# Feed-forward pass: two of three normalisations moved from VectorE to ScalarE, and the steps of the engines shifted

## What was changed

Two of the three normalisations, `a` into `xn` and `v` into `x3`, leave DVE. For each, DVE now computes `offset` = -mean x rstd (128x4), and ACT computes `rstd` x row + `offset` in four instructions of 128x128. ACT's order becomes gelu 0, a quarter of `xn`, a quarter of `x3`, gelu 1, and so on, then `xt`. The lags of the stages grow by one to two steps, and POOL's and DVE's orders within a step are new.

```diff
--- before.py
+++ after.py
@@ -1593,10 +1593,12 @@
         stats = [sb(f"stats{i}", [P, 2, TB, 6]) for i in range(3)]
         mv = [sb(f"mv{i}", [P, 2, TB, 2]) for i in range(3)]
         shifted, rstd = [sb(f"shifted{i}", [P, 2, TB]) for i in range(3)], [sb(f"rstd{i}", [P, 2, TB]) for i in range(3)]
+        offset = [sb(f"offset{i}", [P, 2, TB]) for i in range(3)]
         p_t, p_h, p_f, p_z = ps("p_t", [P, 512]), ps("p_h", [P, 2, 512]), ps("p_f", [P, 512]), ps("p_z", [P, 2, 512])
         a_in, x_in = ([sem(f"{n}{s}") for s in range(4)] for n in ("a_in", "x_in"))
         u_stored = [sem(f"u_stored{s}") for s in range(2)]
         stats_done, aggr_done, shift_done, rstd_done = ([sem(f"{n}{i}") for i in range(3)] for n in ("stats_done", "aggr_done", "shift_done", "rstd_done"))
+        offset_done = [sem(f"offset_done{i}") for i in range(3)]
         tiled, xn_done, turned, xt_ready, h_done, gelu_done, f_done, yt_done = (
             sem(n) for n in ("tiled", "xn_done", "turned", "xt_ready", "h_done", "gelu_done", "f_done", "yt_done"))
         z_turned, zn_done, zg_done, xplus_done, v_done, x3_done = (
@@ -1620,7 +1622,7 @@
                 sp.wait_ge(x3_done, b + 1)
                 sp.dma_start(block_rows(store, b), x3[:, s % 2, :].rearrange("p (j c) -> p j c", j=TB)).then_inc(u_stored[s % 2], 16)
 
-            steps(sp, [(0, load), (6, store_x3)])
+            steps(sp, [(0, load), (7, store_x3)])
             for s in range(2):
                 sp.wait_ge(u_stored[s], 16 * len(range(s, NODE_BLOCKS, 2)))
 
@@ -1643,7 +1645,7 @@
                 pool.tensor_tensor(xplus[:, s % 2, :], xb[:, s, :], b2_block[:, :], ALU.add).then_inc(xplus_done, 1)
 
             pool.wait_ge(tiled, 2 * TB)
-            steps(pool, [(1, x_plus_b2), (0, rstd_of(0, xn_done)), (2, rstd_of(1, zn_done)), (2, rstd_of(2, x3_done))])
+            steps(pool, [(4, rstd_of(1, zn_done)), (0, rstd_of(0, xn_done)), (3, x_plus_b2), (4, rstd_of(2, x3_done))])
 
         @block.vector
         def _(dve):
@@ -1671,14 +1673,17 @@
                                             ALU.subtract, ALU.mult)
                 ins.then_inc(done, 1)
 
+            def find_offset(i, used):
+                def find(b, s, turn):
+                    dve.wait_ge(rstd_done[i], b + 1)
+                    if later(b):
+                        dve.wait_ge(used, b - 1)
+                    dve.scalar_tensor_tensor(offset[i][:, s % 2, :], mv[i][:, s % 2, :, 0], -1.0, rstd[i][:, s % 2, :], ALU.mult, ALU.mult).then_inc(offset_done[i], 1)
+                return find
+
             def stage_a1(b, s, turn):
                 dve.wait_ge(a_in[s], turn * 16 + 16)
                 statistics(0, b, s, a[:, s], xn_done)
-
-            def stage_a2(b, s, turn):
-                if later(b):
-                    dve.wait_ge(turned, b - 1)
-                normalise(0, b, s, xn[:, s % 2], a[:, s], xn_done)
 
             def stage_a3(b, s, turn):
                 dve.wait_ge(f_done, b + 1)
@@ -1706,12 +1711,7 @@
                 dve.wait_ge(v_done, b + 1)
                 statistics(2, b, s, v[:, s % 2], x3_done)
 
-            def stage_b3(b, s, turn):
-                if later(b):
-                    dve.wait_ge(u_stored[s % 2], turn * 32 + s // 2 * 16)
-                normalise(2, b, s, x3[:, s % 2], v[:, s % 2], x3_done)
-
-            steps(dve, [(0, stage_a1), (3, stage_b3), (2, stage_b1), (0, stage_a2), (2, stage_b2), (1, stage_a3)])
+            steps(dve, [(4, stage_b1), (0, stage_a1), (5, find_offset(2, x3_done)), (4, stage_b2), (1, find_offset(0, xn_done)), (3, stage_a3)])
 
         @block.tensor
         def _(pe):
@@ -1747,7 +1747,7 @@
                     ins = pe.transpose(p_z[:, s % 2, j * D:(j + 1) * D], yt[:, s % 2, j * P:(j + 1) * P], k.ident[:, :])
                 ins.then_inc(z_turned, 1)
 
-            steps(pe, [(1, ffn), (0, turn_in), (1, turn_z)])
+            steps(pe, [(3, ffn), (2, turn_in), (3, turn_z)])
 
         @block.scalar
         def _(act):
@@ -1757,14 +1757,44 @@
                     act.wait_ge(yt_done, b - 1)
                 act.activation(xt[:, s % 2, :], p_t[:, :], ACT.Identity, scale=k.col_of("g1"), bias=k.col_of("b1")).then_inc(xt_ready, 1)
 
-            def gelus(b, s, turn):
-                for c in range(4):
+            def gelu(c):
+                def piece(b, s, turn):
                     act.wait_ge(h_done, b * 4 + (c + 1))
                     if later(b, 1):
                         act.wait_ge(f_done, b)
                     act.activation(hidden[:, c, :], p_h[:, c % 2, :], ACT.Gelu, bias=k.col_of(f"bf1_{c}")).then_inc(gelu_done, 1)
-
-            steps(act, [(1, gelus), (0, take_x)])
+                return piece
+
+            def normal_x(j):
+                def piece(b, s, turn):
+                    cols = slice(j * D, (j + 1) * D)
+                    if j == 0:
+                        act.wait_ge(offset_done[0], b + 1)
+                        if later(b):
+                            act.wait_ge(turned, b - 1)
+                    ins = act.activation(xn[:, s % 2, cols], a[:, s, cols], ACT.Identity,
+                                         bias=offset[0][:, s % 2, j:j + 1], scale=rstd[0][:, s % 2, j:j + 1])
+                    if j == TB - 1:
+                        ins.then_inc(xn_done, 1)
+                return piece
+
+            def normal_out(j):
+                def piece(b, s, turn):
+                    cols = slice(j * D, (j + 1) * D)
+                    if j == 0:
+                        act.wait_ge(offset_done[2], b + 1)
+                        if later(b):
+                            act.wait_ge(u_stored[s % 2], turn * 32 + s // 2 * 16)
+                    ins = act.activation(x3[:, s % 2, cols], v[:, s % 2, cols], ACT.Identity,
+                                         bias=offset[2][:, s % 2, j:j + 1], scale=rstd[2][:, s % 2, j:j + 1])
+                    if j == TB - 1:
+                        ins.then_inc(x3_done, 1)
+                return piece
+
+            pieces = []
+            for c in range(4):
+                pieces += [(3, gelu(c)), (1, normal_x(c)), (5, normal_out(c))]
+            steps(act, pieces + [(2, take_x)])
 
         block.__exit__(None, None, None)
 
```

## What the kernel has to compute

```python
    def _L2_gnn_ref(x, edge_index, Wq, Wk, Wv, Wo, bo, Wf1, bf1, Wf2, bf2, g1, b1, g2, b2):
        ...
        x1 = _layernorm(residual + attn, g1, b1)
        ffn = jax.nn.gelu(x1 @ Wf1 + bf1, approximate=False) @ Wf2 + bf2
        return _layernorm(x1 + ffn, g2, b2)
    ...
    x = _layernorm(x + _L2_gnn_ref(x, edge_index, ...), axis=-1)
```

## Where the time went without the edit

| quantity | value |
|---|---|
| time, median of 3 runs | 7681.77 us (7681.42 to 7689.55) |
| the profiled execution's own time | 7697.23 us |
| span of the profiled execution | 7695.4 us |
| busy over the whole span | PE 4335.7, DVE 4864.8, ACT 2389.3, POOL 5106.7 us |
| feed-forward pass: first and last start of the transposes into `p_z` | 4817.4 and 5827.0 us, so 10.41 us a block (1009.6 / 97) |
| `rstd` on POOL (L1636), mean of one | 1010 ns |
| gelu (L1765), mean of one | 687 ns |
| `offset` of another pass (L1506, 128x4), median of one | 129 to 152 ns |

### Profiler output for the unedited kernel

One profiled execution on the slowest core, in us unless ns is written; L12 is line 12 of the kernel. 1 busy time (PEld: TensorE's weight loads), 2 busy tenths in 40 slices (PEclk: granted clock), 3 DMA queues, 4 the chain that ended last, 5 costly groups with the idle time before them and its releaser, 6 DMA issues. The chain is left out here.

```text
span 7695.4 us, 90800 instructions
## 1 busy us (share of the span) xinstructions
PE 4335.7 (56%) x16323; PEld 2501.4 (33%) x16323; DVE 4864.8 (63%) x13585; ACT 2389.3 (31%) x4706; POOL 5106.7 (66%) x5455
## 2 busy tenths in 40 slices
PE   7077733333108878865544444888886665655540
PEld 2033311111105545543222222333333444443320
DVE  8088844444444446579788887899995334445558
ACT  0044411111264333357422222333332332322227
POOL 6666657777657777753577776444446777777766
PEclk9589866666559989989877776999998877879985
DMA  1088823333477778889422222222224668879989
GB/s 43 8 212 216 209 63 66 64 63 66 105 219 200 196 209 267 256 286 371 159 50 48 48 51 52 74 74 77 74 78 145 199 192 259 267 250 307 312 283 336
DMA packets 902445, 1241.59 MB, mean 161 GB/s; under 512 B 119938, under 2 KB 527045, under 8 KB 901505
## 3 DMA queue, kind: packets, MB, share of 16 engines
q1 hardware_dynamic: 725948, 993.30, 42.2%
q0 software_dynamic: 172480, 245.20, 13.4%
q10 hardware_dynamic: 3910, 1.98, 0.1%
HBM read 814.64 MB, written 451.49 MB: 165 GB/s over the span
## 5 line engine op out<-in xcount | busy, mean ns | idle before, releaser
L643 POOL DMA_INDIRECT table<-layer_y,layer_stage x392 | 656.6, 1675 | 187.7 <-issue 94.3
L911 POOL DMA_INDIRECT pair<-sage_y,at_pair x588 | 621.5, 1057 | 204.1 <-issue 171.8
L505 POOL DMA_INDIRECT sorted<-sort_cargo,sort_place x392 | 390.1, 995 | 227.4 <-DVE sort_cargo L418 117.7
L911 POOL DMA_INDIRECT pair<-conv_y,at_pair x392 | 424.5, 1083 | 134.6 <-issue 104.3
L903 POOL DMA_INDIRECT sage_rows<-pair,at_other x392 | 400.2, 1021 | 131.7 <-issue 118.6
L1003 PE MATMUL sage_p_m<-sage_ut,all_w 128*128 128x512 f32 x588 | 382.2, 737 | 153.1 <-DVE sage_ot L1118 149.6
L1765 ACT ACTIVATE ffn_hidden<-ffn_p_h,vec 128x512 f32<-128x512 f32 x392 | 269.5, 687 | 508.4 <-PE ffn_p_h L1731 508.4
L1634 POOL TENSOR_TENSOR ffn_shifted<-ffn_mv,eps 128x4 f32<-128x4 f32 x294 | 59.1, 201 | 554.7 <-DVE ffn_mv L1665 538.3
L1731 PE MATMUL ffn_p_h<-ffn_xt,Wf 128*128 128x512 f32 x784 | 417.6, 638 | 0.9 <-ACT ffn_xt L1758 0.9
L1740 PE MATMUL ffn_p_f<-ffn_hidden,Wf 128*128 128x512 f32 x784 | 417.6, 625 | 0.0
L741 PE MATMUL layer_p_s<-ident,layer_xs_rows 128*128 128x128 f32 x196 | 54.3, 432 | 579.5 <-DMA layer_xd_rows<-in_x,layer_stage 579.5
(11 more groups left out here) (297 smaller groups left out, 14500.2 us busy)
## 6 DMA issues: line engine op xcount, KB each, us to landing
sage_a<-pair SPq DMA_DIRECT2D x196, 512.0 KB
pair<-sage_yo SPq DMA_DIRECT2D x294, 256.0 KB
pair<-sort_zeros SPq DMA_DIRECT2D x98, 512.0 KB
pair<-conv_yo SPq DMA_DIRECT2D x196, 256.0 KB
conv_a<-pair SPq DMA_DIRECT2D x98, 512.0 KB
value_a<-pair SPq DMA_DIRECT2D x98, 512.0 KB
last_a<-pair SPq DMA_DIRECT2D x98, 512.0 KB
sage_same<-same SPq DMA_DIRECT2D x147, 256.0 KB
```

Of the source, the lines that this page charges most:

```text
L505: pool.indirect_dma_start(out=k.sorted_dram[w][:, :], out_offset=bass.IndirectOffsetOnAxis(ap=place[w][:, s, j:j + 1], axis=0), in_=cargo[ ...
L643: pool.indirect_dma_start(out=target, out_offset=bass.IndirectOffsetOnAxis(ap=index[:, j:j + 1], axis=0), in_=rows[:, j * D:(j + 1) * D], ...
L911: pool.indirect_dma_start(out=halves, out_offset=bass.IndirectOffsetOnAxis(ap=k.at_pair[:, t:t + 1], axis=0), in_=y[:, b % 4, j * D:(j + 1 ...
```

## Timing with the edit

Run time went up by 8.2%.

The kernel became slower: 8324.6 us median (8309.23 to 8328.21, 4 runs) against 7685.66 us before, a ratio of 1.082, estimated over all runs (95% interval 1.0807 to 1.0834). The profiled execution has a span of 8325.7 us.

A forecast was written before the change was run, and what follows sets the result against it. A ring of waits through DVE, ACT and PE was to bound the pass at 14.1 us a block against 10.41: about 360 us over 98 blocks, plus 10 for the longer pipeline and 25 for the clock, giving 8080 us (8010 to 8210).

The forecast's parts named there:

- the ring of waits: Feed-forward pass: DVE's late xn offset, ACT's quarters and gelu 1, PE's products and yt wait in turn, one block a turn.
- what the lower clock costs: PE standing still about 5 us a block may drop its clock part of the time; 25 us allowed, more in the range.
- DVE's stretch: On DVE, from the statistics of z to the offset: 6.94 us from the earlier trace, plus 0.13 for the offset.
- The ring's length: DVE, ACT, PE, yt, transposes and handovers summed to 14.1 us a block against 10.41, 3.7 more.
- the 4.1 us on PE: PE's work in the ring, including four products (f1, h3, f2, f3) at 0.86 us each and transposes of 0.66.
- The other side: If quarters found offsets ready, PE would set the pace at about 8.7 us a block, about 7520 us; faster 0.04.

## Afterwards

### Why the prediction was wrong in size

The forecast was 8080 us, between 8010 and 8210, with slower at 0.94. The direction and the ring of waits were right; the time, 8324.6 us, lies above the range. Two terms of the sum were too small: what the lower clock costs, which is the step that failed, and DVE's stretch.

**The main cause, right.** The prediction said that a ring would set the pace: DVE computes the offset for the next `xn` only behind its whole z stage (the second normalisation up to the statistics of `v`), ACT has a quarter of that `xn` between gelu 0 and gelu 1, gelu 1 holds PE's products, and DVE can't begin its next step until PE has finished the block. The trace of the changed kernel shows the three waits once a block (ACT 6.5 us, PE 5.9, DVE 7.5), and with the one 0.13 us instruction that computes the offset moved ahead of the z stage the kernel took 7636.04 us, 689 less than the change and 0.6% less than the kernel before. The late offset is what made the change slow; the moved normalisations cost nothing of the kind.

**The ring's length, right at the full clock.** It was summed to 14.1 us a block. With PE's wait filled by five unread products a block, so that its clock stayed at 1.00, and with POOL's `xplus` out of DVE's way, a block took 14.21 us and the kernel 8070.99 us. DVE's stretch was then 6.97 us (5401.51 to 5408.48), where 6.94 had been put.

**The clock, mis-sized: the step that failed.** The prediction said that the 4.1 us on PE could stretch by up to as much again at the lower level, and allowed 25 us for it, about 0.26 us a block; no row gave that size. In the block shown the granted clock was 0.62 after the stop of 5.83 us, over the four products of the ring, which took 5.95 us; with the stop filled by six unread products it was 1.00 and they took 3.93. It was so in nearly every block: the four took 5.92 us as the middle value over 95 blocks. The kernel with the stop filled took 8144.29 us, so this term is 180 us (8324.6 - 8144.29), and 155 us of it were missing. The stop itself had been forecast, at about 5 us; what was wrong was to treat its effect on the clock as an exception: the mean clock from 5200 to 5400 us was 0.80, where it had been 0.96.

**DVE's stretch, mis-sized.** The prediction took it over from the trace before, 6.94 us plus 0.13 for the offset. It measured 7.79 from the first statistics to the start of the offset. POOL's new order, which the diff shows, puts `xplus` (POOL's sum of residual and bias, 1.26 us) beside `zg` (DVE's product by `g2`), and `zg` then took 1.52 instead of 0.69 us; its end, 5409.40, lies 0.55 us after the end of `xplus` at 5408.85. In the ring at full clock that is 73 us, as the two kernels with filled stops show (8144.29 us with six unread products a block, 8070.99 with five and `xplus` moved; PE still waited about 0.8 us for gelu 1 in both). The Trainium skill, page "SBUF — State Buffer", section "SBUF: two separate sides", says that a DVE instruction with two SBUF inputs and a GpSimd instruction that reads SBUF exclude each other for a whole instruction. `zg` reads two SBUF tiles, and the trace agrees: 0.69 us in each kernel where `xplus` was moved away, with medians of 1.52 to 1.53 where it wasn't.

The two missing parts make 228 us (155 + 73), and 8080 + 228 = 8308, 17 us short of the 8324.6 measured. This split depends on the order. With `xplus` moved and the stop not filled, the kernel took 8306.79 us, 18 less than the change, and the intervals overlap; from there the filling took off 236 us (8306.79 - 8070.99). So no cost of DVE's longer stretch is shown while the clock was low, and of the two terms only the clock is large enough to leave the range by itself: 8080 + 155 = 8235 lies above 8210, 8080 + 73 = 8153 doesn't.

**The other side.** The strongest way to a faster kernel was put at about 7520 us, with PE setting the pace of some 8.7 us a block if the offsets were ready. With the offset moved a block took 9.85 us: the quarter of `xn` still waited 1.25 us in the block shown, and DVE waited about 0.9 us a block for the transposes (53.1 us in 61 blocks) and 0.3 us for PE (20.3 in 60), so that bound wasn't reached. Which of these waits holds the block at 9.85 us was not tried.

### What to carry to other kernels

When work moves to an engine that runs in order, ask for each new wait in its list which instruction of the other engine, in the same step, must have run by then, and whether that one waits in turn for what stands behind the new wait; such a ring sets the block time, however low the loads are. Sum the ring's terms with the conditions that the ring itself makes: a stop of PE in each block also slows the products after it, and an instruction's time is only taken over if its neighbours on the other engine are the same. And a gain inside a ring can be hidden by the next term, so a null result there needs a second run with that term held fixed.

### What the runs showed of the hardware that was not expected

Adding work made the kernel faster: 588 unread products, six a block, took 180 us off, because the granted clock of PE stayed at 1.00 from 5200 to 5400 us, where it was 0.80 without them.

A shorter ring did not mean a shorter block. With `xplus` moved away, `zg` was back at 0.69 us and PE's stop became 0.83 us shorter (5.08 instead of 5.91 us, middle values of the pass), but the products after it took 6.73 us instead of 5.92; in one block of each trace the granted clock over them was 0.55 and 0.62. A turn from `yt` to `yt` took 17.05 us in the changed kernel and 17.04 with `xplus` moved (middle values of the pass). What sets the moment at which the clock rises was not tried.
